# Fused decoder layer on 8 cores: keys ahead of the queries, separate mask products, query copies and maxima in halves, 30 fillers and one opening filler left out

**Trace summary.** The page is one execution under the profiler, slowest core; times in us unless marked ns, Lnnn a source line. Parts: engine busy times, 40 slices in busy tenths (PEclk is TensorE's granted clock), DMA queues, the critical chain, the costliest instruction groups (busy, mean ns, idle before and its releaser), DMA issues.

```text
span 137.7 us, 3127 instructions; the slowest of 8 cores (136.5 to 137.7 us)
## 1 busy us (share of the span) xinstructions
PE 129.2 (94%) x997; PEld 99.8 (72%) x997; DVE 101.3 (74%) x350; ACT 86.5 (63%) x202; POOL 75.6 (55%) x132
## 2 busy tenths in 40 slices
PE   6999989999999996998999999999999999999980
PEld 2667673676696874685659566986897999999960
DVE  5037964989969769894895578999764897858672
ACT  1586599678698666758979964493383474333260
POOL 8739149366687888550514668328286273086510
PEclk9999999999999999999999999999999999999998
DMA  2575110027830281200000000000000000000101
GB/s 78 150 160 127 42 37 5 7 76 224 262 128 0 76 286 43 57 0 2 5 0 0 0 5 0 0 2 0 5 2 0 0 5 0 0 0 5 38 0 40
DMA packets 6985, 6.43 MB, mean 47 GB/s; under 512 B 1143, under 2 KB 6714, under 8 KB 6714
## 3 DMA queue, kind: packets, MB, share of 16 engines
q1 hardware_dynamic: 6392, 5.88, 15.1%
q10 hardware_dynamic: 578, 0.36, 0.8%
HBM read 4.93 MB, written 0.26 MB: 38 GB/s over the span
## 4 chain that ended last, share of the span: by engine, by line
PE 71%; DVE 21%; issue 3%; ACT 2%; POOL 0%; DVEq 0%; ACTq 0%
PE bank L714 10%; DVE negmax L982 8%; PE bank L700 6%; PE bank L701 5%; PE bank L702 5%; PE bank L644 5%; PE bank L598 5%; PE bank L512 5%; PE bank L619 4%; PE bank L624 3%; PE bank L539 3%; PE bank L653 3%; PE bank L572 3%; PE bank L597 3%; PE bank L606 2%
## 5 line engine op out<-in xcount | busy, mean ns | idle before, releaser
L982 DVE TENSOR_REDUCE negmax<-bank 128x4 f32<-128x512 f32 x48 | 30.4, 683 | 3.4 <-PE bank L598 3.3
L1243 POOL TENSOR_SCALAR_AFFINE_SELECT PT<-PT 128x512 f32<-128x512 f32 x32 | 19.4, 638 | 22.3 <-ACT PT L863 22.3
L863 ACT ACTIVATE PT<-bank 128x512 f32<-128x512 f32 x48 | 25.8, 621 | 4.0 <-PE bank L619 2.3
L700 PE MATMUL bank<-hT_hi,w_hi 128*128 128x256 f32 x64 | 19.1, 299 | 0.2 <-issue 0.2
L701 PE MATMUL bank<-hT_hi,w_lo 128*128 128x256 f32 x64 | 18.0, 281 | 0.0
L702 PE MATMUL bank<-hT_lo,w_hi 128*128 128x256 f32 x64 | 18.0, 281 | 0.0
L754 ACT ACTIVATE Qs<-bank 128x512 fp32r<-128x512 f32 x24 | 14.2, 597 | 5.9 <-PE bank L606 3.0
L598 PE MATMUL bank<-KD,Qs 128*128 128x512 f32 x32 | 16.3, 581 | 0.0
L714 PE MATMUL bank<-w_f,G 128*128 128x128 f32 x128 | 16.2, 276 | 0.0
L714 PEld LDWEIGHTS bank<-w_f,G 128*128 128x128 f32 x128 | 15.4, 192 | 0.1
L512 PE MATMUL bank<-idle_b 128*128 128x512 bf16 x35 | 13.7, 454 | 1.2 <-DVE idle_b L1178 1.2
(11 more groups left out here) (178 smaller groups left out, 299.5 us busy)
## 6 DMA issues: line engine op xcount, KB each, us to landing
w_f<-w_in SPq DMA_DIRECT2D x1, 2048.0 KB, 10.0
KCD<-KC SPq DMA_DIRECT2D x16, 64.0 KB, 2.0
w_f<-w_in SPq DMA_DIRECT2D x1, 1024.0 KB, 6.6
XLT<-xT_in SPq DMA_DIRECT2D x4, 64.0 KB, 3.1
CLT<-cT_in SPq DMA_DIRECT2D x4, 64.0 KB, 3.2
XL<-x SPq DMA_DIRECT2D x4, 64.0 KB, 3.0
Wckv<-w_crosskv ACTq DMA_DIRECT2D x1, 128.0 KB, 3.6
b_rows<-bias_out SPq DMA_DIRECT2D x1, 128.0 KB, 2.7
```

The costliest lines, as they stand in the source:

```text
L700: mm(o, w13_hi[:, c:c + P], hT_hi[:, tokens], start=True, stop=False)
L863: nc.scalar.activation(PT[turn(n)][c][:, :], bank("B1", n, c)[:, :], ACT.Exp, scale=SCALE).then_inc(read_sem("B1", n, c), 1)
L982: V.tensor_reduce(negmax[turn(n)][:, c, :], v3(bank("A4", n, c)[:, :], P), AX.X, ALU.max, negate=True).then_inc(read_sem("A4", n, c), 1)
L1243: G_.affine_select(out=pt, in_=pt, pattern=[[0, 4], [1, P]], compare_op=ALU.is_ge, fill=0.0, base=0, channel_multiplier=-1).then_inc(causa ...
```

**Timings so far.**

| | before |
|---|---|
| median of 3 runs (lowest to highest) | 139.09 us (138.65 to 139.32) |
| the profiled execution: its time, span of its slowest core | 139.45 us, 137.7 us |
| PE, DVE, ACT, POOL busy | 129.2, 101.3, 86.5, 75.6 us |
| chain that ended last, by engine | PE 71%, DVE 21%, issue 3%, ACT 2% |

**Computes.**

```python
# x and ctx: (32, 128, 128) float32; 16 query heads of 8 features
x = layernorm(x + self_attn(x))          # 4 key heads, causal, biases, layernorm before Wo
x = layernorm(x + cross_attn(x, ctx))    # rms_norm of x, 16 key heads from ctx, no mask
x = layernorm(x + ffn(x))                # below

def ffn(x):
    h = rmsnorm(x, ln1_w)
    q, k, v = split(h @ wqkv.T)          # rotary q and k, 4 key heads, causal
    x = x + softmax(causal(q @ k.T * 8 ** -0.5)) @ v @ wo.T
    h = rmsnorm(x, ln2_w)
    weights = top2(softmax(h @ gate_w.T))          # 8 experts
    y = sum(weights[e] * ((silu(h @ w1[e].T) * (h @ w3[e].T)) @ w2[e].T) for e in range(8))
    return x + y
```

**Patch.**

- The 30 `warm` stages are gone from PE's list, and 4 instead of 5 fillers stand ahead of it.
- A3k no longer waits for the copy of the queries, and it stands ahead of A3 in part of the steps.
- The mask product that opens each masked score bank is a stage of its own (N0 to N3), placed in PE's list ahead of A4.
- A3 and A5 (the transposes and ScalarE's copies into Qs), M1 and M2 are each two stages, one per half of the heads, with semaphores of their own. The key copies of CONTEXT stay whole.
- The lists of all four engines and the bank table are written anew. PE leaves out a wait that an earlier one already covers, and several waits of all engines are moved or left out.

```diff
-WARM_FIRST = 5
+WARM_FIRST = 4
 ORDERS = {
     "PE":
-        "warm.11 warm.7 warm.29 A2.0 warm.0 warm.19 A2.1 warm.25 A3.0 warm.5 warm.20 A3.1 A3k.0 warm.16 A2.2 A2.3 A3k.1 A4a.0 "
...
+        "A2.0 A2.1 A3k.0 N1.0 N0.0 N2.0 A3a.0 A3b.0 A3k.1 A3a.1 A3b.1 N3.0 A4a.0 A4b.0 A2.2 N2.1 N2.3 N0.1 A2.3 N1.1 A4a.1 "
...
+            def until(signal, count):
+
+                if count > waited.get(signal, 0):
+                    pe.wait_ge(signal, count)
+                    waited[signal] = count
...
+            def A3(n, half):
...
+                split_ready(n)
+                for i, g in enumerate(heads_):
+                    t = nc.tensor.transpose(o[:, cols(i)].bitcast(F32R), src[:, 4 * g:4 * g + 4, :].bitcast(F32R), ident_r[:, :])
+                t.then_inc(qkT_done[half], 1)
 
             def A3k(n):
 
                 if kind_of(n) in (SELF, ROPE):
-                    pe.wait_ge(*is_read("q", n))
-                    nc.tensor.transpose(take("k", n)[:, 0:P].bitcast(F32R), T3[turn(n)][:, Q_SLOTS:Q_SLOTS + KV, :].bitcast(F32R), ident_r[:, :]
+                    o = take("k", n)
+                    until(init_act, IDENT_R)
+                    split_ready(n)
+                    nc.tensor.transpose(o[:, 0:P].bitcast(F32R), T3[turn(n)][:, Q_SLOTS:Q_SLOTS + KV, :].bitcast(F32R), ident_r[:, :]
                                         ).then_inc(kT_done, 1)
 
+            def mask(n, g):
+
+                if kind_of(n) != CROSS:
+                    o = take("A4", n, g)
+                    until(init_act, MASK_B)
+                    mm(o[:, :], ident_b[:, :], mask_b[:, :, :], start=True, stop=False)
+
             def A4(n, half):
...
-                    if k != CROSS:
-                        mm(o[:, :], ident_b[:, :], mask_b[:, :, :], start=True, stop=False)
...
-            def A5(n):
-
-                pe.wait_ge(m_done, level(m_done, n))
-                o = take("A5", n)
-                for g in range(4):
+            def A5(n, half):
+
+                o = take("A5", n, half)
+                pe.wait_ge(m_done[half], level(m_done[half], n))
+                for i, g in enumerate((2 * half, 2 * half + 1)):
...
-            def A5(n):
-
-                act.wait_ge(qmT_done, level(qmT_done, n))
-                cp(Qs[turn(n)][:, :], bank("A5", n)[:, :]).then_inc(read_sem("A5", n), 1)
+                act.wait_ge(qkT_done[half], level(qkT_done[half], n))
+                cp(Qs[b][:, now], bank("q", n, half)[:, 0:2 * P]).then_inc(read_sem("q", n, half), 1)
+
+            def A5(n, half):
+
+                now = half_cols(half)
+                act.wait_ge(qmT_done[half], level(qmT_done[half], n))
+                cp(Qs[turn(n)][:, now], bank("A5", n, half)[:, 0:2 * P]).then_inc(read_sem("A5", n, half), 1)
...
+            def M1(n, half):
+
+                of = heads_of(half)
+                dve.wait_ge(*is_read("A4", n, 2 * half + 1))
+                V.tensor_copy(T3[turn(n)][:, of, MAX_HI].bitcast(F32R),
+                              negmax[turn(n)][:, :, :].rearrange("p g c -> p (g c)")[:, of]).then_inc(m_hi[half], 1)
+
+            def M2(n, half):
+
+                of = heads_of(half)
+                dve.wait_ge(m_hi[half], level(m_hi[half], n))
+                V.tensor_tensor(T3[turn(n)][:, of, MAX_LO].bitcast(F32R),
+                                negmax[turn(n)][:, :, :].rearrange("p g c -> p (g c)")[:, of],
+                                T3[turn(n)][:, of, MAX_HI], ALU.subtract).then_inc(m_done[half], 1)
```

More of the change, by code:

```diff
@@ L1 @@
 from contextlib import ExitStack
+from functools import partial
 import concourse.bass as bass
@@ L48 @@
     "PE":
[14 rows of a table removed]
-    "ACT":
[11 rows of a table removed]
-    "DVE":
[12 rows of a table removed]
-    "POOL":
[6 rows of a table removed]
-}
[L98 to L101, removed]
[15 rows of a table added]
+    "ACT":
[12 rows of a table added]
+    "DVE":
[14 rows of a table added]
+    "POOL":
[6 rows of a table added]
+}
+BANKS = ("0123456702 1672043561 7461524761 3457614352 1457230456 1234506134 2513475216 3042157642 3157063145 "
+         "2613451720 6531740265 7431052741 3052741230 7514075147 0517023514 0356143251 4637250134 2354702130 "
+         "5214570214 5721452712 5741275061 2342176417 3261742675 4037540312 6371653465 2074136417 4521745023 "
+         "7607145623 10746")
 def kind_of(n):
@@ L135, in outputs_of @@
     n = int(n)
-    k = kind_of(n) if n < STEPS and name[0] in "ABC" else None
+    k = kind_of(n) if n < STEPS and name[0] in "ABCN" else None
     if name == "fold":
@@ L142, in outputs_of @@
         return [("k", n)] if k in (SELF, ROPE) else []
-    if name in ("A2", "A3"):
-        return [({"A2": "qkv", "A3": "q"}[name], n)]
+    if name in ("A3a", "A3b"):
+        return [("q", n, "ab".index(name[2]))] if k != CONTEXT or name == "A3a" else []
+    if name == "A2":
+        return [("qkv", n)]
     if name == "downB" and n == EXPERTS - 1:
@@ L151, in outputs_of @@
     if name in ("A4a", "A4b", "B1a", "B1b"):
-        return [(name[:2], n, c) for c in ((0, 1) if name[2] == "a" else (2, 3))]
+        made = [(name[:2], n, c) for c in ((0, 1) if name[2] == "a" else (2, 3))]
+        return [] if name[0] == "A" and k != CROSS else made
+    if name in ("N0", "N1", "N2", "N3"):
+        return [("A4", n, int(name[1]))] if k != CROSS else []
+    if name in ("A5a", "A5b"):
+        return [("A5", n, "ab".index(name[2]))]
     return [(name, n)]
@@ L376, in program @@
         lo_done = step_sem("lo_done", 0, 0, 1, 1)
-        qkT_done = step_sem("qkT_done", 1, 1, 1, 1)
+        qkT_done = [step_sem("qkT_done0", 1, 1, 1, 1), step_sem("qkT_done1", 1, 0, 1, 1)]
         kT_done = step_sem("kT_done", 1, 0, 0, 1)
         s_done = [step_sem(f"s_done{h}", 2, 0, 2, 2) for h in range(2)]
-        m_hi = step_sem("m_hi", 1, 0, 1, 1)
-        m_done = step_sem("m_done", 1, 0, 1, 1)
-        qmT_done = step_sem("qmT_done", 1, 0, 1, 1)
+        m_hi = [step_sem(f"m_hi{h}", 1, 0, 1, 1) for h in range(2)]
+        m_done = [step_sem(f"m_done{h}", 1, 0, 1, 1) for h in range(2)]
+        qmT_done = [step_sem(f"qmT_done{h}", 1, 0, 1, 1) for h in range(2)]
         st_done = [step_sem(f"st_done{h}", 2, 0, 2, 2) for h in range(2)]
@@ L442, in cols, with heads_of, half_cols @@
             return slice(P * j, P * j + P)
+        def heads_of(half):
+            return slice(Q_SLOTS // 2 * half, Q_SLOTS // 2 * half + Q_SLOTS // 2)
+        def half_cols(half):
+            return slice(2 * P * half, 2 * P * half + 2 * P)
         def attention(stage, *args):
@@ L485, in _ @@
                 sp.wait_ge(zero_kcd, j + 1)
-                sp.wait_ge(*is_read("q", step_of(CONTEXT, j)))
+                sp.wait_ge(*is_read("q", step_of(CONTEXT, j), 0))
                 for c in range(4):
@@ L503, in _ @@
             mm = nc.tensor.matmul
+            waited = {}
+            def until(signal, count):
+                if count > waited.get(signal, 0):
+                    pe.wait_ge(signal, count)
+                    waited[signal] = count
             def take(*output):
-                if read_before[output]:
-                    pe.wait_ge(read_sem(*output), read_before[output])
+                until(read_sem(*output), read_before[output])
                 return bank(*output)
@@ L521, in A1 @@
                     return
-                pe.wait_ge(*is_read("C3", step_of(SELF if k == CROSS else CROSS, j)))
-                nc.tensor.transpose(take("xT", n)[:, 0:P], R[j][:, :], ident[:, :]).then_inc(xT_done, 1)
+                o = take("xT", n)[:, 0:P]
+                until(*is_read("C3", step_of(SELF if k == CROSS else CROSS, j)))
+                nc.tensor.transpose(o, R[j][:, :], ident[:, :]).then_inc(xT_done, 1)
             def A2(n):
@@ L535, in A2 @@
                 else:
-                    pe.wait_ge(*is_read("xT", n))
+                    until(*is_read("xT", n))
                     if k == CROSS and j == 0:
-                        pe.wait_ge(*is_read("fold", 0))
+                        until(*is_read("fold", 0))
                 t = mm(o, xT[:, :], w[:, :], start=True, stop=bias is None)
@@ L556, in fold, with split_ready @@
                 mm(take("fold", 1)[:, 0:P], ln_b_rows, W_norm[:, 0:P], start=True, stop=True).then_inc(w_fold, 1)
-            def A3(n):
-                k, b = kind_of(n), turn(n)
-                if k in (SELF, CONTEXT):
-                    pe.wait_ge(*is_read("qkv", n))
-                else:
-                    pe.wait_ge(lo_done, level(lo_done, n))
-                if n == 0:
-                    pe.wait_ge(init_act, IDENT_R)
-                if k == CONTEXT:
-                    pe.wait_ge(init_pool, INIT_ALL)
-                src = TK[b] if k == CONTEXT else T3[b]
-                o = take("q", n)
-                for g in range(4):
-                    t = nc.tensor.transpose(o[:, cols(g)].bitcast(F32R), src[:, 4 * g:4 * g + 4, :].bitcast(F32R), ident_r[:, :])
-                t.then_inc(qkT_done, 1)
```

(196 more changed lines are left out.)

**After the run.** Change in run time: +0.83%.

| | before | after |
|---|---|---|
| median of 5 runs (lowest to highest) | 139.09 us (138.65 to 139.32) | 140.79 us (140.03 to 152.28) |
| ratio to before, 95% interval | | 1.0083 (1.0053 to 1.0114) |
| profiled execution, span of its slowest core | 139.45 us, 137.7 us | 140.03 us, 137.9 us |
| spans of the eight cores in it | 136.5 to 137.7 us | 134.5 to 137.9 us |
| PE, DVE, ACT busy | 129.2, 101.3, 86.5 us | 125.5, 105.0, 88.5 us |

The kernel is 0.8% slower, where 137.2 us was forecast.

What follows compares the result with a forecast made beforehand. TensorE was taken as the bound from 30 us on (71% of the chain), VectorE's maxima from 12 to 19 us; 139.1 - 2.1 - 0.6 + 0.8 gave about 137.2 us, range 135.0 to 139.7 us.

Steps and rivals of the forecast that it cites:

- Fillers leave the chain, count half of them: 2.1 us less.: TensorE's list: removing fillers saves 0.6 us in the opening plus 1.5 us, half of the later 3.0 us on the chain.
- my 1.5: TensorE behind the first eight fillers: half of their 3.0 us on the chain comes back, 1.5 us less.
- of the first eight fillers only 0.6 us delay the first projection: Opening: eight fillers take 3.60 us; weights loaded at 4.21 us, so only the last 0.6 us counts as saved.
- Mask products ahead and halved copies: 0.6 us less: Way from transpose to scores: a shorter path saves about 0.3 us on a few occasions, 0.6 us less.
- 24 more small operations on VectorE: 0.8 us more: VectorE: 24 operations of about 0.2 us add 4.9 us; four in the maxima-bound stretch put 0.8 us on the chain.
- The rival: TensorE without fillers in gaps falls to half rate for some 5 us of work: about 5 us, 142 us; chance slower 0.16.

**Why the prediction was wrong.**

**The main cause.** The change took 31 fillers away and wrote the lists anew, and the new lists leave TensorE partly idle in two places, at 51 to 56 us and at 66 to 70 us (core 4 busy 1.17 and then 1.44 of 2 us in the second). Behind either, the granted clock of some of the eight cores falls from 1.00 to 0.50 for a few microseconds, and the slowest core sets the time. With 11 fillers put back in these two places alone, and everything else of the change kept, the kernel took 138.38 us, 0.993 of the kernel before, where the change as it is has 1.0083: the lost clock costs 1.5%, 2.1 us. In none of those six runs did a core have a mean clock below 0.99, while in each of the three fastest runs of the change as it is one or two had 0.972 to 0.986. With six more in the opening it took 137.46 us, 0.9873. The other way round, the kernel before with nothing but its fillers removed took 142.03 us, 1.0206.

**"Fillers leave the chain, count half of them: 2.1 us less."** This is the step that failed, by its sign. I read the fillers as time on the chain that comes back, 3.0 us behind the first eight. What the old order shows in their place is a loss of 2.1% when they go. Even on cores that kept their clock little came back: without its fillers the kernel before had two such cores in its profiled execution, and they took 126.1 and 126.2 us from their first scores to their end, against 126.3 to 126.8 us with the fillers, about 0.4 us instead of my 1.5. A filler on the chain says that TensorE ran it next in its fixed list; whether the stage behind it was ready sooner, and what the clock does if the filler goes, the chain does not say.

**The opening, "of the first eight fillers only 0.6 us delay the first projection".** As a price of fillers this failed in its direction too. The 4.21 us that I took for the arrival of the weights is when TensorE itself began to load them, behind the fillers; in the kernel after they had landed by 3.23 us on core 1, and the projection started at 3.19 to 3.46 us, against 4.45 to 4.63 us. But a pause for the next load followed (core 1 waited 0.24 us, core 4 0.58 us), and on five of eight cores in the profiled execution the products stayed at half pace until about 9 us. Those reached their first scores at 9.46 to 9.69 us, the core that did best at 8.00 us. Six fillers in the opening made the kernel 0.9 us faster (137.46 against 138.38 us). That all eight cores still reached them sooner than before (9.75 to 11.03 us) is due to the new order: the old order without its fillers reached them at 10.89 to 11.74 us on seven of eight cores.

**"Mask products ahead and halved copies: 0.6 us less"; "24 more small operations on VectorE: 0.8 us more".** The sum of the two was forecast as a small loss; together with the new order it is a gain. On a core that kept its clock the change ran in 134.4 to 135.3 us with the 17 fillers in, where the cores of before took 136.5 to 137.7 us. That 2 us or so is what the rewritten lists, mask stages and halves gain, and it is had almost wholly ahead of the first scores: with the 17 fillers these start at 8.04 to 9.06 us and 126.2 to 126.5 us follow, where in the kernel before they started at 9.75 to 11.03 us and 126.3 to 126.8 us followed. The new list also puts two projections behind the first scores that stood ahead of them; how the gain divides among order, mask stages and halves was not tried. The count of the small operations was right and their price was not: M1 and M2 take 12.7 us instead of 4.8, 7.9 us more where I had 4.9, since some of them wait for GpSimd (below).

**The rival.** The strongest way to a slower end was named with the right mechanism, a clock that falls where fillers filled gaps, and with too large a price: 5 us, 142 us. It costs 2.1 us in the kernel after, because a fall covers less work than the 5 us that I assumed. The granted clock of core 4 over three stretches of 2 us from 68 us was 0.78, 0.50 and 0.87; by these figures an estimated 1.7 us of work at full rate was lost. The core took 128.4 us from its first scores to its end, where the seven others took 126.3 to 126.9 us. What was wrong was its chance, 0.16. Two facts that lay in the profile before should have raised it. Fillers stood in places where TensorE has little else to do, the very places whose emptiness is the risk; and there are eight cores, so a fall that each core meets only sometimes is met by one of them nearly every time. Of the 10 runs with six fillers in the opening and the two holes open, nine had at least one such core.

**The size.** The forecast of 137.2 us is near what this change gives with 17 more fillers, 137.46 us. That is no support for the sum: it counted gains from fillers that were losses and missed a gain of the new order of about the same size.

**What to carry to other kernels.**

Before dummy work is taken off TensorE's list, ask of each stretch what remains: where little does, look at the granted clock behind it on every core, not on the slowest or the median one. When the time is the maximum of many cores, a loss that strikes a core now and then is paid in nearly every run, so read several runs core by core; two groups of times with a mean clock of 0.97 to 0.99 on one core in the slower one are its mark. A few fillers in the holes that the trace shows (21 in all here, 35 in the kernel before) kept the clock and cost nothing that the times show, since each takes the bank and the wait of the stage behind it.

**What the runs showed of the hardware that was not expected.**

- The pauses behind which the clock fell are short: on core 4 in the hole at 66 us none was over 0.9 us (0.49 and 0.81 us as the trace counts them). Cores with the same holes kept their clock, and which core loses it changes from run to run.
- The loss at 54 us costs more than that at 66 us: cores with a mean clock of 0.971 to 0.973 ended at 137.7 to 138.7 us, those of 0.985 to 0.987 at 136.7 to 137.9 us. It lasts longer: with six fillers in the hole at 66 us only, core 0 had a granted clock of 0.87, 0.50, 0.50, 0.50 and 0.92 over the stretches of 2 us from 54 us, an estimated 3.4 us of work at full rate, and took 129.6 us from its first scores to its end, its seven neighbours 126.3 to 126.5 us.
- A sparse stretch alone is not enough: core 4 of the kernel before was busy for 0.95 of 2 us from 52 to 54 us, and its clock stayed at 1.00.
- A tiny VectorE operation can take as long as GpSimd's. The cast of M1 on 128x8 elements takes 169 ns in the median of 24 and 1.20 us on the chain at 67 us. VectorE and GpSimd of core 4 in the kernel after (start us, us; the timeline):

```profile
67.07 1.20 DVE L1027 CAST T<-negmax 128x8 fp32r<-128x8 f32 x1
...
66.96 1.27 POOL L1320 TENSOR_TENSOR w_lo<-w_f,w_hi 128x512 fp32r<-128x512 f32 x1
```

It ends at 68.27 us, GpSimd's subtraction at 68.23 us. On core 1 the pair ends at 66.36 and 66.34 us, and from 20.76 us two casts of the same line hold the chain of core 1 for 2.25 us; on core 4 that pair of casts ends at 24.93 us and GpSimd's clearing of a tile at 24.91 us. The maxima, which read PSUM, keep their pace beside GpSimd: two take 1.27 us from 65.77 us, while it masks PT from 64.59 to 67.00 us, and two elsewhere take 1.28 us. The Trainium skill, "SBUF — State Buffer", "SBUF: two separate sides", says that one pair of SBUF ports is shared by GpSimd and those VectorE operations that run in a two-port mode or have two inputs in SBUF, and that whichever starts first holds it for its whole instruction while the other waits. The trace agrees: GpSimd started first at 66.96 us, and the cast ended when it did. This wait feeds the hole at 66 us, where VectorE is busy all the time and TensorE waits for M2. Whether moving the GpSimd operation would close the hole was not tried.
